# A coupling network's small layers split by tokens over column tiles, with TensorE's steps in another order

**Profile.** One profiled execution on the slowest core, in us unless ns is written; L12 is line 12 of the kernel. 1 busy time (PEld: TensorE's weight loads), 2 busy tenths in 40 slices (PEclk: granted clock), 3 DMA queues, 4 the chain that ended last, 5 costly groups with the idle time before them and its releaser, 6 DMA issues. The chain is left out here.

```text
span 404.5 us, 6734 instructions; the slowest of 8 cores (398.7 to 404.5 us)
## 1 busy us (share of the span) xinstructions
PE 358.0 (89%) x2558; PEld 208.4 (52%) x2558; DVE 259.5 (64%) x459; ACT 250.0 (62%) x477; POOL 76.3 (19%) x97
## 2 busy tenths in 40 slices
PE   7588799999999999999998888599999999958770
PEld 2244233333333333333344576599999999946330
DVE  0898989899999999997021164246543564793336
ACT  1399178888888888888987222752445347712432
POOL 1711100010102116110110212432223241412000
PEclk9999979999999999999998699699999999995756
DMA  6100094100000000001010000000000000000000
GB/s 152 69 0 0 9 290 103 42 27 3 29 4 27 6 28 2 29 4 29 2 30 1 2 0 0 1 2 2 2 1 2 0 2 2 0 0 2 1 0 26
DMA packets 10296, 9.38 MB, mean 23 GB/s; under 512 B 4664, under 2 KB 7384, under 8 KB 10136
## 3 DMA queue, kind: packets, MB, share of 16 engines
q1 hardware_dynamic: 10120, 8.95, 7.9%
q10 hardware_dynamic: 144, 0.00, 0.0%
HBM read 8.44 MB, written 0.32 MB: 22 GB/s over the span
## 5 line engine op out<-in xcount | busy, mean ns | idle before, releaser
L439 DVE TENSOR_REDUCE b_half_max<-b_max_ps 128x2 f32<-128x1024 f32 x128 | 151.1, 1216 | 12.8 <-PE b_max_ps L506 12.4
L381 ACT ACTIVATE b_early<-b_score_ps 128x512 f32<-128x512 f32 x240 | 130.4, 601 | 26.1 <-PE b_score_ps L631 16.7
L631 PE MATMUL b_score_ps<-b_q,b_k 64*128 64x512 f32 x240 | 87.9, 453 | 0.8 <-DMA b_q<-b_shift_t 0.8
L506 PE MATMUL b_max_ps<-b_k,b_q 64*128 64x512 f32 x256 | 82.9, 461 | 4.3 <-DVE b_half_max L439 3.4
L558 PE MATMUL b_out_ps<-b_early,b_v 128*9 128x256 f32 (+1 forms) x888 | 76.7, 417 | 2.2 <-ACT b_outs L351 1.3
L631 PEld LDWEIGHTS b_score_ps<-b_q,b_k 64*128 64x128 f32 x240 | 36.9, 188 | 54.4 <-ACT b_early L381 45.5
L506 PEld LDWEIGHTS b_max_ps<-b_k,b_q 64*128 64x128 f32 x256 | 33.9, 187 | 13.6 <-DVE b_half_max L439 8.9
L291 POOL TENSOR_TENSOR held_attended<-b_outs,a_xt 128x512 f32<-128x512 f32 x7 | 8.9, 1273 | 147.9 <-DMA a_xt<-inverse_rows 147.9
L558 PEld LDWEIGHTS b_out_ps<-b_early,b_v 128*9 128x9 f32 x888 | 13.2, 88 | 42.7 <-issue 21.1
L973 ACT ACTIVATE d_qkv<-d_ps 128x256 f32<-128x256 f32 x32 | 12.0, 384 | 29.7 <-DVE d_by_sin L1048 29.7
L1136 DVE SCALAR_TENSOR_TENSOR d_state<-d_state,held_keep,d_ps 128x512 f32<-128x512 f32 x14 | 10.5, 748 | 30.7 <-PE d_ps L1218 29.7
(11 more groups left out here) (194 smaller groups left out, 514.0 us busy)
## 6 DMA issues: line engine op xcount, KB each, us to landing
a_xt<-inverse_rows SPq DMA_DIRECT2D x7, 256.0 KB
held_wqkv<-in_wqkv SPq DMA_DIRECT2D x1, 1536.0 KB, 8.3
a_xt<-in_xT SPq DMA_DIRECT2D x2, 256.0 KB, 4.4
b_early<-in_cos SPq DMA_DIRECT2D x2, 256.0 KB, 7.5
b_early<-in_sin SPq DMA_DIRECT2D x2, 256.0 KB, 7.9
b_q<-b_shift_t SPq DMA_DIRECT2D x32, 4.0 KB
held_w<-in_w SPq DMA_DIRECT2D x2, 256.0 KB, 8.5
held_residual<-in_x SPq DMA_DIRECT2D x1, 512.0 KB, 4.1
```

What stands on the lines that cost most here:

```text
L381: nc.scalar.activation(probs[:, n % PROBS], scores_of(n), ACT.Exp, scale=float(1.0 / np.sqrt(np.float32(HD)))).then_inc(probs_ready, 1)
L439: nc.vector.tensor_reduce(half_max[:, u % 2, qb, keys, at - 1:at + 1], max_ps[:, bank - 1:bank + 1], AX.X, ALU.max).then_inc(max_read, 1)
L506: nc.tensor.matmul(max_ps[:, m % MAX_BANKS], q[rows_of(hh), pair_of(j, hh), first:first + P], k_[rows_of(hh), pair_of(j, hh), keys * N:(ke ...
L631: nc.tensor.matmul(scores_of(n), k_[rows_of(h), pair_of(j, h), kb * P:(kb + 1) * P], q[rows_of(h), pair_of(j, h), half * N:(half + 1) * N] ...
```

**Timings so far.**

- median of 3 runs: 408.0 us (404.62 to 444.24)
- profiled execution: 406.27 us
- its span, slowest core: 404.5 us (all cores 398.7 to 404.5)
- PE, DVE, ACT, POOL busy: 89%, 64%, 62%, 19%
- 355 to 360 us: granted TensorE clock 1.00
- 375 to 380 us: PE busy 2.68 of 5 us, clock 0.98
- 380 to 385 us: PE busy 4.75 of 5 us, clock 0.50
- 385 to 390 us: PE busy 2.39 of 5 us, clock 0.50
- 390 to 395 us: PE busy 4.58 of 5 us, clock 0.65

**Reference program.**

```python
def _coupling_net(h, w1, b1, w2, b2, w3, b3, w4, b4):
    h = _gelu(h @ w1 + b1)                # 128 -> 128
    h = _gelu(h @ w2 + b2)                # 128 -> 64
    h = _gelu(h @ w3 + b3)                # 64 -> 32
    return jax.nn.sigmoid(h @ w4 + b4)    # 32 -> 1

gf = _global_net(x.mean(axis=1, keepdims=True), ...)   # 128 -> 64 -> 32 -> 1
out = x                                                # 4 x 1024 x 128, float32
for _ in range(3):
    tf = _coupling_net(out, ...)
    coupling = 0.1 + adaptive_range * (0.7 * gf + 0.3 * tf - 0.5) * 2.0
    out = out + coupling * _twist(out)                 # twist: quarters swapped and negated
x = _layernorm(x + out)
```

**Change tried.** Layers two and three are made as two matmuls of 128 tokens, which write to different partitions of one bank (0 to 63 and 64 to 127, then 0 to 31 and 32 to 63), so that the gelus after them read 128 columns of 128 or 64 partitions and not 256 columns. Layer four is one matmul against a matrix `w4_pair` with `w4` on its block diagonal, which GpSimd builds. Layer four's and the global net's results move to other banks. `w3`, `w4` and the biases of layers two and three are held twice, one copy under the other, by four more loads. The steps of the pairs alternate on TensorE and ScalarE, and the products are made in four parts between the layers of the first cycle.

```diff
-        later = [name for name in held if name in io and name not in ("ident", "wqkv")]
+        later = [(held[name][at:at + size], io[name]) for name, size, copies in held["loads"] for at in range(0, copies * size, size)]
...
-            for name in later:
-                sp.dma_start(held[name][:], io[name]).then_inc(consts_loaded, 16)
+            for table, source in later:
+                sp.dma_start(table, source).then_inc(consts_loaded, 16)
             sp.dma_start(held["residual"][:], io["x"].rearrange("(t c p) d -> p t c d", c=CPT, p=P)).then_inc(consts_loaded, 16)
...
-        l4_ps = psum("f_l4_ps", [P, N])
-
-        g1_ps, g2_ps, g3_ps = (l4_ps[:, 64 + 8 * n:65 + 8 * n] for n in range(3))
+        l4_ps = [l23_ps[m][:, 3 * P:3 * P + PAIR] for m in range(2)]
+        global_ps = psum("f_global_ps", [P, N])
...
-        g1, g2, g3 = sb("f_g1", [P, 2, W]), sb("f_g2", [64, 2, W]), sb("f_g3", [32, 2, W])
+        g1, g2, g3 = sb("f_g1", [P, 2, W]), sb("f_g2", [P, 2, P]), sb("f_g3", [P // 2, 2, P])
...
+            nc.gpsimd.memset(w4_pair[:], 0.0).then_inc(w4_ready, PAIR)
+            pool.wait_ge(w4_ready, PAIR)
+            for c in range(PAIR):
+                rows = slice(c * 32, (c + 1) * 32)
+                nc.gpsimd.tensor_copy(w4_pair[rows, c:c + 1], w4[rows]).then_inc(w4_ready, 1)
+            pool.wait_ge(w4_ready, 2 * PAIR)
...
             def layer2(cycle, m):
                 act.wait_ge(layer_done[m], LAYERS * cycle + 2)
-                nc.scalar.activation(g2[:, m], l23_ps[m][0:64, 0:W], ACT.Gelu, bias=cb2[:, 0:1]).then_inc(layer_read[m], 1)
+                nc.scalar.activation(g2[:, m], l23_ps[m][:, 0:P], ACT.Gelu, bias=cb2[:, 0:1]).then_inc(layer_read[m], 1)
 
             def layer3(cycle, m):
                 act.wait_ge(layer_done[m], LAYERS * cycle + 3)
-                nc.scalar.activation(g3[:, m], l23_ps[m][0:32, W:2 * W], ACT.Gelu, bias=cb3[:, 0:1]).then_inc(layer_read[m], 1)
+                nc.scalar.activation(g3[:, m], l23_ps[m][0:P // 2, W:W + P], ACT.Gelu, bias=cb3[:, 0:1]).then_inc(layer_read[m], 1)
 
             def layer4(cycle, m):
                 act.wait_ge(layer_done[m], LAYERS * cycle + 4)
-                nc.scalar.activation(tanh_t[:, m], l4_ps[:, m * PAIR:(m + 1) * PAIR], ACT.Tanh, scale=0.5,
+                nc.scalar.activation(tanh_t[:, m], l4_ps[m], ACT.Tanh, scale=0.5,
                                      bias=half_b[:, 0:1]).then_inc(layer_read[m], 1)
 
-            act.wait_ge(global_done, 1)
-            nc.scalar.activation(g1s[:], g1_ps[0:64], ACT.Gelu, bias=gb1[:, 0:1]).then_inc(global_read, 1)
+            def global_layer(n, out, product, of, bias):
+                act.wait_ge(global_done, n)
+                if of == ACT.Tanh:
+                    act.wait_ge(small_ready, 1)
+                nc.scalar.activation(out, product, of, bias=bias, scale=0.5 if of == ACT.Tanh else 1.0).then_inc(global_read, 1)
+
+            global_layer(1, g1s[:], g1_ps[0:64], ACT.Gelu, gb1[:, 0:1])
             layers(0, 0)
-            act.wait_ge(global_done, 2)
-            nc.scalar.activation(g2s[:], g2_ps[0:32], ACT.Gelu, bias=gb2[:, 0:1]).then_inc(global_read, 1)
+            global_layer(2, g2s[:], g2_ps[0:32], ACT.Gelu, gb2[:, 0:1])
             layers(0, 1)
-            act.wait_ge(global_done, 3)
-            act.wait_ge(small_ready, 1)
-            nc.scalar.activation(tanh_g[:], g3_ps, ACT.Tanh, scale=0.5, bias=half_b[:, 1:2]).then_inc(global_read, 1)
-            for cycle in range(CYCLES):
-                for m in range(2):
-                    if cycle:
-                        layers(cycle, m)
-                for m in range(2):
-                    layer2(cycle, m)
-                for m in range(2):
-                    layer3(cycle, m)
-                for m in range(2):
-                    layer4(cycle, m)
+            layer2(0, 0)
+            layer3(0, 0)
+            global_layer(3, tanh_g[:], g3_ps, ACT.Tanh, half_b[:, 1:2])
+            layer2(0, 1)
+            layer4(0, 0)
+            layer3(0, 1)
+            layer4(0, 1)
+            for cycle in range(1, CYCLES):
+                layers(cycle, 0)
+                layer2(cycle, 0)
+                layers(cycle, 1)
+                layer3(cycle, 0)
+                layer2(cycle, 1)
+                layer4(cycle, 0)
+                layer3(cycle, 1)
+                layer4(cycle, 1)
...
                     last = nc.tensor.transpose(l23_ps[m][:, c % PAIR * P:(c % PAIR + 1) * P], own[:, c], ident[:])
                 last.then_inc(turned, 1)
-            for m in range(2):
+            def first_layer1(m):
                 pe.wait_ge(turn_read, m + 1)
                 nc.tensor.matmul(l1_ps[m][:, 0:W], w1[:], xt[:, pair_of[m]].rearrange("p c t -> p (c t)"), start=True, stop=True).then_inc(layer_done[m], 1)
-            pe.wait_ge(global_read, 1)
-            nc.tensor.matmul(g2_ps[0:32], gw2[:], g1s[:], start=True, stop=True).then_inc(global_done, 1)
-            pe.wait_ge(small_ready, 1)
-            for k in range(2):
-                for c in range(OWN):
-                    last = nc.tensor.matmul(uv_ps[:, k, c * P:(c + 1) * P], xt[:, c], (w1, w1_turned)[k][:], start=True, stop=True)
-            last.then_inc(uv_done, 1)
-            pe.wait_ge(global_read, 2)
-            nc.tensor.matmul(g3_ps, gw3[:], g2s[:], start=True, stop=True).then_inc(global_done, 1)
...
-            for cycle in range(CYCLES):
-                for m in range(2):
-                    if cycle:
-                        layer1(cycle, m)
-                for m in range(2):
-                    pe.wait_ge(layer_read[m], LAYERS * cycle + 1)
-                    nc.tensor.matmul(l23_ps[m][0:64, 0:W], w2[:], g1[:, m], start=True, stop=True).then_inc(layer_done[m], 1)
-                for m in range(2):
-                    pe.wait_ge(layer_read[m], LAYERS * cycle + 2)
-                    nc.tensor.matmul(l23_ps[m][0:32, W:2 * W], w3[:], g2[:, m], start=True, stop=True).then_inc(layer_done[m], 1)
-                for m in range(2):
-                    pe.wait_ge(layer_read[m], LAYERS * cycle + 3)
-                    if cycle or m:
-                        pe.wait_ge(layer_read[1 - m], LAYERS * (cycle + m))
-                    else:
-                        pe.wait_ge(global_read, 3)
-                    for c in range(PAIR):
-                        last = nc.tensor.matmul(l4_ps[:, m * PAIR + c:m * PAIR + c + 1], g3[:, m, c * P:(c + 1) * P], w4[:], start=True, stop=True)
-                    last.then_inc(layer_done[m], 1)
+            def layer2(cycle, m):
+                pe.wait_ge(layer_read[m], LAYERS * cycle + 1)
+                for c in range(PAIR):
+                    last = nc.tensor.matmul(l23_ps[m][c * 64:(c + 1) * 64, 0:P], w2[:], g1[:, m, c * P:(c + 1) * P], start=True, stop=True)
+                last.then_inc(layer_done[m], 1)
+
+            def layer3(cycle, m):
+                pe.wait_ge(layer_read[m], LAYERS * cycle + 2)
+                for c in range(PAIR):
+                    rows = slice(c * 64, (c + 1) * 64)
+                    last = nc.tensor.matmul(l23_ps[m][c * 32:(c + 1) * 32, W:W + P], w3[rows], g2[rows, m], start=True, stop=True)
+                last.then_inc(layer_done[m], 1)
+
+            def layer4(cycle, m):
+                pe.wait_ge(layer_read[m], LAYERS * cycle + 3)
+                pe.wait_ge(w4_ready, 2 * PAIR)
+                nc.tensor.matmul(l4_ps[m], g3[:, m], w4_pair[:], start=True, stop=True).then_inc(layer_done[m], 1)
+
+            def both_products(m, k):
+                if (m, k) == (0, 1):
+                    pe.wait_ge(small_ready, 1)
+                for c in range(m * PAIR, (m + 1) * PAIR):
+                    last = nc.tensor.matmul(uv_ps[:, m, k * W + c % PAIR * P:k * W + (c % PAIR + 1) * P], xt[:, c], (w1, w1_turned)[k][:], start=True, stop=True)
+                last.then_inc(uv_done, 1)
+
+            first_layer1(0)
+            pe.wait_ge(global_read, 1)
+            nc.tensor.matmul(g2_ps[0:32], gw2[:], g1s[:], start=True, stop=True).then_inc(global_done, 1)
+            first_layer1(1)
+            layer2(0, 0)
+            both_products(0, 0)
+            layer3(0, 0)
+            pe.wait_ge(global_read, 2)
+            nc.tensor.matmul(g3_ps, gw3[:], g2s[:], start=True, stop=True).then_inc(global_done, 1)
+            layer2(0, 1)
+            both_products(0, 1)
+            layer4(0, 0)
+            layer3(0, 1)
+            both_products(1, 0)
+            layer4(0, 1)
+            both_products(1, 1)
+            for cycle in range(1, CYCLES):
+                layer1(cycle, 0)
+                layer2(cycle, 0)
+                layer1(cycle, 1)
+                layer3(cycle, 0)
+                layer2(cycle, 1)
+                layer4(cycle, 0)
+                layer3(cycle, 1)
+                layer4(cycle, 1)
...
-            dve.wait_ge(uv_done, 1)
-            for k in range(2):
```

(27 more changed lines are left out.)

**Effect.** The kernel now needs 0.54% less time.

The changed kernel takes 405.02 us in the median of 23 runs, the kernel before 407.76 in as many. The ratio is 0.9946, with a 95% interval of 0.9926 to 0.9967: some 2.2 us less (0.0054 x 407.8), between 1.3 and 3.0. It is faster, by more than the uncertainty of the measurement and by far less than 2%.

The account below looks back on a forecast made before the run. The last stage was taken as a chain of latencies between TensorE, ScalarE and VectorE. A 5.5 us gain there less 2.3 for four extra loads gave 3.2 net, from 406.3 to 403.1 us, range 399.5 to 407.0.

Parts of the forecast that it names:

- the first of the last stage's three cycles: Last stage: moving products from ahead of layer two (3.19 us) brings pair 0's mixed block some 2.3 us earlier, pair 1's hardly.
- The extra loads: Ahead of the second unit's shift moves: four loads, 0.78 us issue each, 2 to 2.6 us more stall; 2.3 subtracted.
- The layers' durations: Last stage, per pair: layers two and three 0.6 us instead of 0.95, layer four 0.5, gelus of 128 columns 0.36.
- The two later cycles: Last stage after cycle one: pair 0 waits on TensorE behind pair 1 in cycle two; last tanh near 390.4, was 395.68.
- The base: Whole kernel: the profiled execution's 406.3 us, from which the net gain of 3.2 us was taken.
- The rival of the forecast: Last stage and loads: non-overlapping tiles, pair 0 held back, full issue cost eat the gain; 408.5 us; no separate chance given.

**Why the prediction had the direction and missed the size.**

The time was put at 403.1 us, and it is 405.0 (404.7 in the median that goes with the ratio). The range held it and the direction was right, but the gain was over-stated: 3.2 us were forecast, and by the ratio it is 2.2 (1.3 to 3.0). Set against the median before of 407.8 us, the stated time even promises 4.7 us, twice what was measured.

**The main cause of the outcome** is the sum of two effects that lie 300 us apart. In the last stage the layers by column tiles are shorter: with them, the separate banks and the products read by pair, but the steps in the old order, the stage took 34.1 us where it had been 38.3, and with the new order 33.7, a gain of 4.6 us in all. In the attention, the four extra constant loads in front of the second unit's shift moves take about half of that back: those loads alone made the kernel before 2.7 us slower (ratio 1.0067), and with its second copies loaded three units later the changed kernel was 5.6 us faster than before and not 2.2.

**The step that failed is the first of the last stage's three cycles.** The forecast let the spread products bring pair 0's mixed block 2.3 us earlier and leave pair 1's about where it was, and put the stage's gain at 5.5 us; it measured 4.6. (By the forecast's own two times for the last tanh, 395.68 and 390.4, the gain is 5.3.) It took for granted that TensorE's clock would rise in the first cycle as it had before. In the kernel before it was back at 1.00 on eight cores of eight, 6.2 to 6.5 us into the stage. With the products spread between the small layers it came back on two of eight, and on three of eight in the kernel that differs from it only by loading the second copies later. On the other cores the whole stage runs at 0.50, each part of the products takes 1.15 to 1.17 us, pair 0's mixed block comes 1.1 us earlier instead of 2.3, and pair 1's comes 1.3 us later than before (14.7 us after the stage's start against 13.4). On the cores whose clock came back they come 2.1 and 1.3 us earlier, and the stage takes 31.5 us, which is better than the forecast had it. So the gain is 6.8 us on these and 3.9 on the others, 4.6 in the mean. With the products back to back, all else kept, the clock came back on eight of eight cores and the stage took 32.8 us; with the short layers in the old order, behind the products, it came back on eight of eight too. So it is the spreading that keeps the clock down on most cores, not the split layers. What decides on which cores it comes back all the same, although their instructions are the same, was not settled here. The Trainium skill, page "TensorE: Matmul & The Clock Gate", section "Part 1: The HAM clock gate", says that the moment of the release varies from run to run. Here the moment hardly varied where the clock came back (6.3 to 6.5 us into the stage on those five cores), and on the eleven others there was none at all.

**The extra loads, put at 2.3 us: the size came out, in part by luck.** Each load was to cost 0.78 us of issue, and the stall of TensorE, which on the profile's slowest core waited 0.77 us already, was to grow by 2 to 2.6. Counted from the issue of the large weight load, the second unit's moves went out 1.9 us later in the changed kernel and 2.4 later with the loads alone, so a load cost 0.5 to 0.6 us. And five cores of eight had no such wait before, so the mean wait grew only from 0.4 us to 1.9 with the change and to 2.1 with the loads alone. Yet the stretch that holds it, from that load to the sending of the first unit's sums, grew by 2.1 to 2.2 us from 28.4, and the unit behind it by 0.1 to 0.2 from 21.0. What was not foreseen stands beside the wait in the traces: where the stall was long, TensorE's granted clock fell from 1.00 to 0.50 for 3.4 or 6.8 us. In the four kernels that have the four loads in this place it fell on 13 of 32 cores, three of them in the changed kernel, after stalls of 1.7 to 3.7 us; on seven others stalls of 1.6 to 3.0 us left it as it was. It fell on none of the 16 cores whose loads stood as before or whose second copies came later, with stalls of at most 1.4 us. How much of the 2.3 us is the fall of the clock no run tells apart. The Trainium skill, page "TensorE: Matmul & The Clock Gate", section "Part 1: The HAM clock gate", says that the throttled state is the default and activity releases it; the clock of 0.50 behind a stretch without matmuls, and its return to 1.00 in the dense work behind that, agree.

**The layers' durations: near.** A pair's layer two was put at 0.6 us and took 0.70 at the half clock (0.95 before); layer three 0.6, measured 0.57 to 0.64; layer four 0.5, measured 0.51 to 0.60; a gelu of 128 columns 0.36, measured 0.36 to 0.37. The tiles overlap, though not to the half: 24 matmuls of layer two with a mean of 448 ns are 4.2 us of busy time on core 3, where before 12 with a mean of 561 ns took 5.0. The forecast took this from 888 matmuls of 417 ns in 76.7 us of busy time. That alone doesn't show it: matmuls on the whole array overlap in these records too (112 of 128x128 with a mean of 275 ns in 13.6 us). The Trainium skill, page "TensorEngine Tiling (Array Packing)", section "Key Properties", has different tiles run their matmuls in parallel; 10.8 us of matmuls in 4.2 us of busy time agree. With pair 1's first mixed block about where it was (380.2) and the last tanh at 390.4, the forecast left 10.2 us between them; it took 10.9 on a core at half clock and 10.6 on one whose clock came back, where it had been 15.5. The two later cycles were sized within 0.7 us.

**The base was low.** The sum started from the one profiled execution of 406.3 us, while the median before that goes with the ratio is 407.0. This makes 0.7 us of the 1.6 by which 403.1 misses 404.7, and the over-stated gain makes the other 1.0, to rounding.

The rival of the forecast, by which tiles that don't overlap, pair 0 held back by pair 1 and all of the issue cost would give 408.5 us, failed on its first link: the tiles do overlap, and the last stage gained 4.1 us even in the old order.

**What to carry to other kernels.**

A small load is not free when it stands ahead of a transfer that an engine waits for: look at the queue's issue times and at the first wait behind them, however far that is from the place where the data are used, and put loads that nobody needs yet behind it. Before work is spread into the gaps of a chain, look at the granted clock where it now stands together: a block of dense matmuls can be what brings the clock up for the steps behind it, and the price of spreading it is then a slower chain (34.4 us on eleven cores of sixteen here against 31.5 on the others, and 32.8 on all with the products together). Compare such stages core by core and count the cores at each clock, as their mean hides two distinct times.

**What the runs showed that was not expected.**

- One program, in one execution, had two lengths of its last stage, 31.4 to 31.5 and 34.3 to 34.5 us, and nothing between: in the changed kernel and in the same with the second copies of its constants loaded later, together five cores at the first and eleven at the second. TensorE's records show no idle time on core 4 of the changed kernel from 371.68 to 382.80 us, and its granted clock stayed at 0.50 all the same.
- A stall of TensorE of 3.63 us left it at half clock for 6.8 us, and the matmul of 64x512 that took 0.50 us before took 0.79 behind the stall. The unit after it was 0.8 us longer on that core (21.86 us against 21.03).
- The kernel before had two lengths of its last stage as well, 37.6 to 37.8 us on four cores and 38.8 to 38.9 on four: on the first four the clock came back to 1.00 a second time, in the third cycle. In the changed kernel it did so on no core.
- From the last unit's sums to the last stage the same instructions took 161.5 to 166.1 us, from core to core, in every kernel. This scatter is larger than the whole effect of the change, and it is why one profile of a slowest core says little here about 2 us.
